# Third layer of an eight-layer kernel: early weights, maximum subtracted by TensorE, scan begun before chunk 3's setup is done, tail per chunk

**Profile.** One profiled execution on the slowest core, in us unless ns is written; L12 is line 12 of the kernel. 1 busy time (PEld: TensorE's weight loads), 2 busy tenths in 40 slices (PEclk: granted clock), 3 DMA queues, 4 the chain that ended last, 5 costly groups with the idle time before them and its releaser, 6 DMA issues.

```text
span 1187.6 us, 11501 instructions
## 1 busy us (share of the span) xinstructions
PE 963.5 (81%) x3005; PEld 552.3 (47%) x3005; DVE 850.0 (72%) x1146; ACT 653.4 (55%) x1187; POOL 639.1 (54%) x448
## 2 busy tenths in 40 slices
PE   6779875888779863799999999875878777774996
PEld 3334332333247432688888888431323323233784
DVE  5995348999676476566666666588999898735664
ACT  5855776000444751455655555778657575362555
POOL 3030134999410141577777777305989898632672
PEclk9979997999999976899999999987989898988998
DMA  2000300000110000766667676000000000001651
GB/s 76 1 0 1 117 16 1 0 1 0 35 27 1 17 7 18 162 148 146 154 140 161 137 159 150 2 0 1 0 0 1 0 1 0 0 20 40 153 135 36
DMA packets 18645, 61.29 MB, mean 52 GB/s; under 512 B 2560, under 2 KB 12416, under 8 KB 12800
## 3 DMA queue, kind: packets, MB, share of 16 engines
q1 hardware_dynamic: 18608, 60.86, 21.8%
HBM read 59.15 MB, written 1.70 MB: 51 GB/s over the span
## 4 chain that ended last, share of the span: by engine, by line
PE 40%; DVE 18%; POOL 10%; issue 7%; ACT 5%; DMA 2%; POOLq 0%; SPq 0%; DVEq 0%; ACTq 0%
PE ps L407 39%; POOL g L1512 6%; DVE g L1540 3%; DVE g L1842 2%; DVE y L2093 2%; ACT rstd L962 2%; ACT g L962 2%; DVE resid L1540 2%; DVE g L2049 1%; POOL rstd L1521 1%; DVE tmp L1540 1%; DMA g<-coef_scratch 1%; DVE parts L1540 1%; DVE g L2093 1%; POOL g L1499 1%
## 5 line engine op out<-in xcount | busy, mean ns | idle before, releaser
L407 PE MATMUL ps<-parts 128*128 128x512 f32 x1704 | 411.8, 402 | 31.4 <-DVE g L1540 12.2
L407 PEld LDWEIGHTS ps<-parts 128*128 128x128 f32 x1704 | 324.5, 192 | 118.0 <-DVE g L1540 13.0
L1463 POOL TENSOR_TENSOR parts<-g,parts 128x512 fp32r<-128x512 f32 x168 | 217.5, 1295 | 156.2 <-ACT parts L962 152.2
L962 ACT ACTIVATE g<-ps 128x512 f32<-128x512 f32 (+2 forms) x298 | 175.9, 595 | 197.1 <-PE ps L407 168.0
L407 PE MATMUL ps<-g,arena 128*128 128x512 f32 (+1 forms) x392 | 191.2, 627 | 38.5 <-POOL g L1499 18.4
L1540 DVE TENSOR_TENSOR ps<-g,ps 128x512 f32<-128x512 f32 x168 | 116.9, 696 | 109.4 <-PE ps L407 87.6
L1512 POOL TENSOR_TENSOR g<-g 128x1024 f32<-128x1024 f32 x64 | 149.0, 2359 | 50.7 <-DVE g L1540 50.7
L962 ACT ACTIVATE parts<-g 128x512 fp32r<-128x512 f32 (+2 forms) x252 | 126.3, 534 | 35.3 <-DVE g L1540 18.0
L1540 DVE TENSOR_TENSOR g<-ps,g 128x512 f32<-128x512 f32 (+1 forms) x164 | 115.5, 704 | 39.6 <-DMA g<-coef_scratch 16.1
L407 PEld LDWEIGHTS ps<-g,arena 128*128 128x128 f32 (+1 forms) x392 | 74.5, 197 | 148.4 <-issue 85.2
L962 ACT ACTIVATE sq<-ps 128x512 f32<-128x512 f32 x56 | 33.1, 596 | 146.5 <-PE ps L407 144.5
(11 more groups left out here) (180 smaller groups left out, 1094.1 us busy)
## 6 DMA issues: line engine op xcount, KB each, us to landing
g<-coef_scratch SPq DMA_DIRECT2D x80, 512.0 KB, 6.2
g<-in_moe_dram SPq DMA_DIRECT2D x42, 192.0 KB, 4.7
g<-in_rope_dram SPq DMA_DIRECT2D x1, 2048.0 KB, 8.7
arena<-in_weights_dram SPq DMA_DIRECT2D x1, 1348.5 KB, 5.8
arena<-in_weights_dram SPq DMA_DIRECT2D x1, 1028.5 KB, 4.9
g<-in_x_dram SPq DMA_DIRECT2D x4, 256.0 KB, 3.9
out_dram<-g SPq DMA_DIRECT2D x4, 256.0 KB, 2.5
arena<-in_weights_dram SPq DMA_DIRECT2D x1, 838.0 KB, 7.1
```

The source lines that it names most:

```text
L407: return nc.tensor.matmul(o, lhsT, rhs, start=start, stop=stop, **kw)
L962: return nc.scalar.activation(o, i, func, **kw)
L1463: pv.tensor_tensor(hid_lo[:, cols(c)], g[:, 6, (c % 2) * N:(c % 2 + 1) * N], hid_hi[:, cols(c)].bitcast(F32), ALU.subtract).then_inc(s["hl ...
```

**Starting point.**

- Median of three runs: 1189.37 us (1188.11 to 1190.2)
- Profiled execution: 1189.36 us, span 1187.6 us
- Mean granted TensorE clock: 0.93
- Busy share: PE, DVE, ACT, POOL: 81%, 72%, 55%, 54%
- Scans of layer 2 (VectorE): 64, 1254 ns median, 206.7 to 305.9 us
- DVE tensor_tensor with a PSUM operand, 512 wide: 696 ns
- ACT activation into `rstd`, 512 wide: 681 ns

**Task.**

```python
q = silu(x @ wq)                     # (n, 16, 8)
k = x @ wk
v = x @ wv
f = concatenate([zeros, k])          # over time
z = cumlogsumexp(f)                  # over time
log_f = z[:, :-1] - z[:, 1:]
k = exp(k - z[:, 1:])
q = concatenate([q * cos, q * sin])
k = concatenate([k * cos, k * sin])
for t in time:                       # S: (16 heads, 16, 8)
    S = exp(log_f)[t] * S + k[t] (outer) v[t]
    o[t] = q[t] . S
g = o * sigmoid(x @ wg1 @ wg2)
normed = g / sqrt(mean(g * g over the head) + 1e-6) * norm_w
return normed @ wo
```

**Patch.** Four things. The weights that layer 2's setup needs are loaded into a free part of the arena ahead of the rest, and the rotation table earlier. k is no longer copied out of PSUM by ScalarE: the running maximum reads it there, and TensorE adds minus the maximum onto it in the same bank, from which ScalarE takes the exponential (GpSimd's second subtraction is gone). Step 0 of the scan begins once chunks 0 to 2 are rotated; chunk 3's sum, q product and rotation come after steps 0 and 1. The tail of chunk c runs among the steps of chunk c+1, each stage at a fixed step, with two alternating banks for the head sums. Some semaphores are merged to make room.

```diff
             def k_of_h(c):
-                pe.wait_ge(s["w_loaded"], 48)
+                pe.wait_ge(s["consts_loaded"], 32)
                 pe.wait_ge(s["h_of2"], c + 1)
-                mm(ps[:, NAM_BANKS[c], :], W(2, "wk"), H(c)).then_inc(s["k_bank2"], 1)
+                mm(ps[:, NAM_BANKS[c], :], W(2, "wk"), H(c), True, False, skip_group_check=True)\
+                    .then_inc(s["k_bank2"], 1)
+            def k_less_max(c):
+                pe.wait_ge(s["m_ready"], c + 1)
+                mm(ps[:, NAM_BANKS[c], :], neg_ident[:, :], G(1, c, 1), False, True, skip_group_check=True)\
+                    .then_inc(s["kd_bank"], 1)
...
             q_of_h(2)
+            k_less_max(2)
             gate_of_h(1)
             var("pre", 2, 3)
-            gate_of_h(2)
             k_of_h(3)
             q_of_h(3)
+            gate_of_h(2)
+            k_less_max(3)
             gate_of_h(3)
...
             pe.wait_ge(s["root_read"], len(ROOTS))
+            spread_v(0)
+            pe.wait_ge(s["q_used"], 3)
+            spread_v(1)
             pe.wait_ge(s["q_used"], CHUNKS)
-            for k in range(3):
-                spread_v(k)
+            spread_v(2)
...
+            def tail_var(which, matrix, c):
+                pe.wait_ge(s["tail_square"], 3 * c + which + 1)
+                mm(heads(c), matrix, tmp[:, cols(c)]).then_inc(s["root_bank"], 1)
+            def tail_out(c):
+                pe.wait_ge(s["nrm_ready"], c + 1)
+                if c:
+                    pe.wait_ge(s["x_ready"], x_at(3) + c)
+                mm(ps[:, WO_BANK, :], wo_normed, y[:, cols(c)]).then_inc(s["centred"], 1)
             for k in range(8 * CHUNKS):
+                e, c = k % 8, k // 8
                 if k + 3 < 8 * CHUNKS:
                     spread_v(k + 3)
+                if c and e == 2:
+                    tail_var(0, W(2, "head_mean"), c - 1)
+                if c and e == 4:
+                    tail_out(c - 1)
+                if c and e == 5:
+                    tail_var(1, averaging, c - 1)
+                if c and e == 7:
+                    tail_var(2, averaging, c - 1)
                 if k:
                     sum_heads(k - 1)
...
 # ScalarE: copy_k and its calls are gone; the tail, per chunk
+            for c in range(CHUNKS + 1):
+                if c < CHUNKS:
+                    copy_v(8 * c + 3)
+                if c + 1 < CHUNKS:
+                    decay(c + 1)
+                if c:
+                    rms_square(c - 1)
+                    tail_root(3 * c - 3, eps6)
+                if c < CHUNKS:
+                    copy_v(8 * c + 7)
+                if c:
+                    post_square(c - 1)
+                    tail_root(3 * c - 2, eps5)
+                    pre_square(c - 1)
+                    tail_root(3 * c - 1, eps5)
...
 # GpSimd
             def less_maximum(c):
                 pool.wait_ge(s["m_ready"], c + 1)
-                pool.wait_ge(s["k2_ready"], c + 1)
-                pv.tensor_tensor(tmp[:, cols(c)], G(1, c, 0), G(1, c, 1), ALU.subtract)
-                pv.tensor_tensor(G(4, c), G(0, c), G(1, c, 1), ALU.subtract).then_inc(s["md_ready"], 1)
+                pv.tensor_tensor(tmp[:, cols(c)], G(1, c, 0), G(1, c, 1), ALU.subtract).then_inc(s["md_ready"], 1)
...
                             k = 8 * c + e + 3
+                            if k == 3:
+                                rotate_q(3)
+                                pool.wait_ge(s["qr_ready"], CHUNKS)
+                                pool.wait_ge(s["kr_ready"], CHUNKS)
...
 # VectorE
-                v.tensor_tensor_scan(G(1, c, 1), G(0, c), G(0, c), g[:, 1, cols(c, 0, 1)],
-                                     ALU.max, ALU.max).then_inc(s["m_ready"], 1)
+                v.tensor_tensor_scan(G(1, c, 1), zero.to_broadcast([P, N]), ps[:, NAM_BANKS[c], :],
+                                     g[:, 1, cols(c, 0, 1)], ALU.add, ALU.max).then_inc(s["m_ready"], 1)
...
             rotate_k(2)
-            silu_q(3)
-            sums(3)
-            rotate_k(3)
             chain(v.tensor_scalar(fast_decay(0), G(4, 0), -1.0, 1.0, ALU.mult, ALU.add))
...
+            def gated_heads(c):
+                dve.wait_ge(s["qm_used"], 8 * c + 8)
+                tt(G(4, c), G(12, c), heads(c)).then_inc(s["og_ready"], 1)
+            def normed_heads(c):
+                dve.wait_ge(s["root_ready"], len(ROOTS) + 3 * c + 1)
+                tt(y[:, cols(c)], G(4, c), rstd[:, cols(c)]).then_inc(s["nrm_ready"], 1)
+            def tail_add(c):
+                dve.wait_ge(s["root_ready"], len(ROOTS) + 3 * c + 2)
+                chain(tt(tmp[:, cols(c)], ps[:, WO_BANK, :], rstd[:, cols(c)]))
+                chain.wait()
+                tt(R(c), R(c), tmp[:, cols(c)], ALU.add).then_inc(s["x_ready"], 1)
+            def tail_h(c):
+                dve.wait_ge(s["root_ready"], len(ROOTS) + 3 * c + 3)
+                tt(H(c), R(c), rstd[:, cols(c)]).then_inc(s["h_ready"], 1)
...
                 last.then_inc(s["st_ready"], 1)
+                if k == 0:
+                    sums(3)
+                    silu_q(3)
+                if k == 1:
+                    rotate_k(3)
+                if k == 3:
+                    dve.wait_ge(s["qr_ready"], CHUNKS)
+                if c and e == 0 and c >= 2:
+                    tail_h(c - 2)
+                if c and e == 1:
+                    gated_heads(c - 1)
+                if c and e == 3:
+                    normed_heads(c - 1)
+                if c and e == 6:
+                    tail_add(c - 1)
```

More of the change, by code:

```diff
@@ L44 @@
 LAYERS = 8
-NORMS = ["pre0", "ln1", "ln2", "rms", "post2", "pre3", "post3",
+NORMS = ["pre0", "ln1", "ln2", "post3",
          "pre4", "post4", "pre5", "post5", "pre6", "post6", "pre7", "post7"]
@@ L59 @@
 SETUP = {name: i + 1 for order in (("bias_bank", "nam_wc_bank", "nam_bias_bank", "wo_bank", "wg_bank", "mo_bank"),
-                                   ("bias_ready", "nam_wc", "nam_bias", "mo_ready"),
-                                   ("nam_setup", "wo_read", "setup2", "f_setup")) for i, name in enumerate(order)}
+                                   ("decay_ready", "mixed_ready", "bias_ready", "nam_wc", "nam_bias", "mo_ready"),
+                                   ("zeroed", "rest_ready", "decay_negated", "nam_setup", "wo_read", "setup2", "f_setup")) for i, name in enumerate(order)}
 FR_BANKS = (0, 1, 2, 5)
@@ L66 @@
 NAM_BANKS = (2, 3, 4, 0)
-Q_BANKS = (7, 1)
+Q_BANKS = (7, 1, 7, 5)
+HEAD_BANKS = (3, 0)
+DECAY_BANKS = (1, 2)
+WO_BANK = 4
 BIG = 1e30
@@ L78 @@
     [("win", 128), ("wout", 128), ("w1", 8), ("b1", 8), ("w2", 8), ("bin", 1), ("b2", 1), ("bout", 1)],
-    [("wq", 128), ("wk", 128), ("wv", 1024), ("wg1", 8), ("wg2", 128), ("wo", 128), ("norm_w", 1),
-     ("head_sum", 1024), ("head_mean", 128)],
+    [("wq", 128), ("wk", 128), ("wg1", 8), ("wg2", 128), ("wo", 128), ("norm_w", 1), ("head_mean", 128),
+     ("wv", 1024), ("head_sum", 1024)],
     [("s", 3)],
@@ L95 @@
 WIDTH = [sum(w for _, w in cols) for cols in LAYOUT]
+EARLY, EARLY_AT = 649, 2448
+AT[2] = {name: (a + EARLY_AT, b + EARLY_AT) if b <= EARLY else (a - EARLY, b - EARLY)
+         for name, (a, b) in AT[2].items()}
 PAIR = 3 * 128
@@ L177, in sandwich @@
[L177 to L186, removed]
+            act_chain raw_ready h1_ready d_ready mix_ready k_bank v_bank r_bank sr_ready pp_ready srd_ready
@@ new lines, in sandwich @@
+            kd_bank kd_used eb_clipped eb_ready ee_ready den_ready rd_ready rw_ready ow_bank x1_ready
+            fr_bank fk_bank relu_ready kk_ready fv_bank sr2_ready fv_used sq_post0 sq_post1 sq_pre1 sq_pre2
+            root_bank root_read root_ready x_of0 x_of1 h_of1 h_of2 nam_s_bank nam_relu nam_used q_bank2
+            k_bank2 g2_bank qc_ready sigq_ready q_used gate_ready decay2_ready m_ready md_ready
+            me_ready s_ready rs_ready vb_bank vb_used v_copied in_pool kr_ready st_ready qm_ready qm_used
@@ new lines, in sandwich @@
+            og_ready nrm_ready tail_square a1_bank a1_relu a2_bank a2_relu a3_bank comb_bank comb_ready
+            lg_bank lg_ready sc_bank coef_ready ct_bank ct_ready g_bank u_bank sg_ready t_ready hid_ready
+            e_done coef_stored coef_loaded0 coef_loaded1 a_ready xs_bank xs_ready conv_ready xa_ready z_bank
+            z_ready dt_bank dt_ready dl_ready du_ready bc_bank bc_read bcp_ready bb_bank cb_bank bs_ready
+            da_ready db_ready hs_done hc_ready hc_pool c_copied sum_done carry_saved x_hi_ready x_split
@@ L187, in sandwich @@
+            gu_hi_ready gu_split d_hi_ready d_split hh_ready hl_ready sc_copied qr_ready fx_split a1_split
+            a2_split yg_ready sum_ready back_ready setup_bank setup_read setup_done""".split()
         s = {n: ctx.enter_context(nc.semaphore(n)) for n in names}
@@ L219, in derived @@
         def derived(layer, a, b):
-            return arena[layer % 2][:, WIDTH[layer] + a:WIDTH[layer] + b]
+            lo = EARLY_AT + EARLY if layer == 2 else WIDTH[layer]
```

(124 more changed lines are left out.)

19 lines of the change are left out of this document (4 added, 15 removed).

**Effect.** The edit cost 0.68% of the run time.

The changed kernel takes 1198.3 us (median of four, 1197.06 to 1199.16) against 1189.78 for the kernel before in the same series: a ratio of 1.0068, 95% interval 1.0049 to 1.0087, 8.5 us slower. The profiled execution has a span of 1195.3 us, 7.7 more than before.

A forecast was written before the change was run, and what follows sets the result against it. VectorE was taken to bound the third layer's scans. Tail -9.6, lower clock +2, added VectorE operations +14 and start -1 gave +5.4 us, softened a little for uneven contention: 1194 us, range 1186 to 1202.

The forecast's parts named there:

- The added operations: Inside the scan VectorE gains 14 operations: 9.7 us at 0.69 each, 14 us with six slowed beside GpSimd.
- the start: Setup and first scans: an earlier first scan against chunk 3's work moved between scans, net gain 1 us.
- The reading of the bound: Layer 3's scans: VectorE busy 99.30 of 99.30 us, so its work moved in is paid in full.
- The tail: Last scan to layer 3's first split: a chain of 19 us instead of 28.6, so 9.6 saved.
- The clock's part: After the last scan: TensorE mostly idle, so its granted clock falls, giving 2 us back.
- The step that failed: Scan operations between SBUF operands beside a busy GpSimd take double: eight of this kind, six slowed by 0.7 us each.
- The inner term: Between scans: chunk 3's sums, q product and rotation products, about 5 us, plus 1 us for a late bank.
- The outer: End of setup: the first scan should begin near 201 us instead of 206.7.
- The subtraction on TensorE: Setup: the new subtracting matmul stands ahead of the variance chunk 3 waits for; no size of its own given.

The follow-up runs named there:

- the late begin: The changed kernel with chunk 3's sum, q product and rotations put back ahead of step 0, everything else kept: 1197.99 us, ratio 1.0062.

**Why the direction was right and the size too small.**

The prediction was 1194 us, 4.6 above before, range 1186 to 1202; the measured time is 1198.3, 8.5 above (1.0068, 1.0049 to 1.0087).

The main cause of the measured outcome, as far as one cause has the largest part: the per-chunk tail adds 14 VectorE operations to the stretch of scans, where VectorE was busy for 99.30 of 99.30 us. With the tail per chunk as the only change of the computation (the early loads stayed too), the stretch grew from 99.2 to 109.4 us while the part behind it shrank from 28.6 to 21.6, and the kernel was 3.5 us slower (1.0026). With the tail put back behind the scan in the changed kernel the time was 1194.03 us, 4.3 us less; against the kernel before of the same series the loss fell from 8.5 to 3.1 us. With spare VectorE operations in place of the tail, and none of the tail's TensorE or ScalarE work, the stretch was again 116.8 us against the changed kernel's 116.2. So it is VectorE's time that is paid.

That the sum came as near as it did is in part luck. The added operations were priced 3.5 us too high and the start 3.3 us too good, and these two errors nearly cancel; what remains of the miss is mostly the 2.2 us of the later layers.

- The reading of the bound, that work moved into the scan stretch is paid in full if it is VectorE's: right.
- The tail. Forecast 9.6 saved less 2 for a lower granted clock, 7.6; measured 7.3. The clock's part showed by itself: with spare matmuls keeping TensorE busy, the granted clock rose from 0.72 to 1.00 and the tail took 18.85 us instead of 21.4, so the term was 2.5 where 2 had been given. The Trainium skill ("TensorE: Matmul & The Clock Gate", section "What's actually happening") has the array at 1.2 GHz when idle and 2.4 GHz when busy; the pairs of 2.07 and 1.12 us here, nearly two to one, agree.
- The 14 added VectorE operations: forecast 14 us, measured 10.2 to 10.5. The step that failed took six of them at double length for GpSimd's sake, from two rotations of the setup that took 3.14 us beside GpSimd. In the scan the h products took 0.66 us; the three residual adds were slowed, to 1.15, and one norm product, to 0.92. For the others GpSimd waited instead: its product that began 0.16 us after a VectorE operation took 2.71 us, not 2.35. The Trainium skill ("SBUF — State Buffer", section "Who interferes with whom") says that a VectorE operation with two SBUF inputs contends with GpSimd's reads and that the order of issue decides who waits. This trace agrees: the h and norm products stand right behind a scan, whose end is also what GpSimd waits for, and begin first; the residual add comes one operation later, began 1.75 us into a run of two GpSimd products, and was the one slowed.
- The start. Forecast: first scan 5.7 us earlier for 6 us of work and wait put between the scans, and less wait for k, net 1 us gained. Measured: 4.3 us earlier, 6.5 us inside, net 2.3 us lost. The inner term was nearly right. The outer was too large by 1.4 us, and the sum had no term for eight matmul records at 163 us which took 5.37 us, partly at the lower clock, where the kernel before had 3.67; these 1.7 us are enough for the difference, but it isn't shown that they are its cause. The remaining error is in the netting: the forecast's own parts, -5.7 and +6, give +0.3 and not -1.
- The subtraction on TensorE was taken as nearly neutral, its matmul being ahead of the variance that chunk 3 waits for. With k copied again the way from those eight records to the first scan was 3.0 us longer, half speed taken out, and 1.8 us longer in the pair of kernels with chunk 3's steps ahead of the scan; so the traces show a gain of 2 to 3 us, hidden in the start's net. The whole times don't show it.
- Not forecast: the layers behind, 2.2 us longer in the profile. 1.7 of these are the last expert layer, 60.8 us at a granted clock of 0.94 against 59.1 at 0.97, with the same instructions. This needn't be the change's doing: of the eight profiles four have 59.1 us there (the kernel before, the one with spare VectorE operations, and both with k copied) and four have 60.8 to 61.6 (the changed kernel, and those with the tail put back, with the late begin and with spare matmuls).

What stays open: 8.5 us less the 3.5 to 5.4 of the tail leaves 3 to 5 us. The start's net 2.3 us and the later layers' 2.2 add up to that in the one profiled execution, and 3.4 of the 4.5 are two places where TensorE ran slower at the lower clock. Whole times don't separate the other parts: with chunk 3's steps put back ahead of the scan the kernel took 1197.99 us, with k copied 1197.86, with both put back 1193.4. These don't add. From 1197.99 to 1193.4, where only the way of subtracting differs, the profiles lay the difference in the layers behind (857.5 against 853.2 us), whose program is the same. What decides whether a given stretch of matmuls gets the lower clock wasn't found.

**What to carry to other kernels.**

Before an epilogue is overlapped with a loop, take the busy share of the engine that would run it in that stretch alone: at 100% every operation moved in is paid at full length, while outside it was hidden partly under other chunks' work. An overlap that leaves one chunk's chain at the end saves less than the chunks it removes: here that chain still took 21.4 of 28.6 us with three of four chunks gone, since it runs with no partner, and 2.5 us of it were the lower clock of a mostly idle TensorE. An earlier begin is worth only what was idle on the bounding engine, less the new waits (here 2.17 us for one bank). And where the same program can differ by 2 to 4 us in layers that weren't touched, a gain of that size is read from its own stretch and not from the whole time alone.

**What the runs showed of the hardware.**

- Spare matmuls among dependent ones made the real ones faster: pairs of 1.12 us instead of 2.07, 2.5 us off a chain of 21.4, though the spare ones stand in the same queue.
- After the same 2.65 us without a matmul, the same eight records took 3.67 us in three profiles and 5.37 in five, with and without the change to the setup ahead of them. The Trainium skill ("TensorE: Matmul & The Clock Gate", section "What's actually happening") says that the number of slow matmuls at the start of a kernel varies between runs of the same kernel. Here the difference lies in the middle of the program and between profiles of different kernels; no run here shows it for one kernel.
- In the kernel with the late begin five executions with a mean granted clock of 0.921 to 0.923 took 1197.2 to 1199.2 us, and the one at 0.932 took 1193.9. The mean clock doesn't fix the time, though: of the kernel before, executions at 0.930 took 1188.3 to 1193.8 us. So single executions differ by 4 to 5 us, and a single profile doesn't stand for the median.
